# A two-layer transformer block on one core: the attention batches' side work placed by a table, score tiles in four banks, modulation in quarter columns

## Chip, cores and metric

One Trainium2 chip, one of its cores. The metric is the device time of one execution in microseconds (us), the median of three runs. Besides there is one profiled execution with its trace. TensorE's granted clock is given as a share of 2.4 GHz.

## What is computed

Two layers on `x` of 4 batches x 256 tokens x 256 features, float32. Each layer is modulated attention, then a modulated expert layer. The part that the change touches:

```python
x = L0_attn_x
mod = (_silu(L0_c) @ L0_wmod).reshape(L0_c.shape[0], 6, 1, -1)      # (4, 256) @ (256, 1536)
sa, ca, ga, sb, cb, gb = (mod[:, 0], mod[:, 1], mod[:, 2], mod[:, 3], mod[:, 4], mod[:, 5])
ga = (2 * (ga >= 0) - 1) * jnp.maximum(jnp.abs(ga), 0.25)
gb = (2 * (gb >= 0) - 1) * jnp.maximum(jnp.abs(gb), 0.25)
h = _layernorm(x, axis=-1) * (1 + ca) + sa
x = x + ga * _L0_attn_ref(h, L0_attn_q_w, L0_attn_kv_w, L0_attn_c_w)
h = _layernorm(x, axis=-1) * (1 + cb) + sb
x = x + gb * _L0_ffn_ref(h, ...)
```

The attention has 16 heads of 16 features (4 heads of keys and values in layer 0, 16 in layer 1), rotated queries and keys, a causal mask and a softmax:

```python
logits = jnp.einsum('bhqd,bhkd->bhqk', q, k_ctx) / math.sqrt(dk) + mask
out = jnp.einsum('bhqk,bhkd->bhqd', jax.nn.softmax(logits, axis=-1), v_ctx)
return out.transpose(0, 2, 1, 3).reshape(Bx, Tx, D_MODEL) @ c_w.T
```

Layer 0's expert layer runs all 8 experts and a shared one, layer 1's gathers rows for the two experts that each token chose.

## The kernel before, in words

`plan()` writes one list of jobs by hand. Each engine goes through the same list in order and does its part of each job, so the list is the order of every engine's queue. A job names the PSUM banks (8 of 128 x 512 float32) that it uses; `before[n]` holds the jobs that had these banks last, and TensorE waits until the engine that empties them is done (`done_...`). Jobs without banks of their own take the next one of a ring.

The stages: a prologue (loads, modulation, normalization and projection of batch 0), attention of layer 0, experts of layer 0, attention of layer 1, dense tiles and expert blocks of layer 1.

Jobs of the prologue and of attention, with (layer, batch, ...) behind them:

- `mod L i`: a third (512 columns) of the modulation on TensorE (L959), copied by VectorE (L1516) to `modr`. `mt L half`: its shifts and scales transposed to `modT`; with `half` 1 VectorE also makes the gates (L1527 to L1530), which SyncE stores and loads again spread over all partitions (`save_gates`, `spread_gates`).
- `st`, `ln`: statistics by VectorE, 1/std by GpSimd, normalization by VectorE (L1539). `xT`: transposes (L975) and ScalarE's modulated copy `hT`.
- `qk`, `rope`, `copies`: projection of queries and keys for 128 tokens (L985), rotation and splitting in three bf16 parts by VectorE (L1558 to L1571), copies of the parts by GpSimd (L1903 to L1910). `v`: projection of values.
- `stq`, `stk`: eight heads of queries or keys transposed (L994) and copied by ScalarE (L1229). I call them stacks.
- `mx0`, `mx1`: scores of four heads (first 128 tokens) or two (second 128) for the maxima of the rows (L1008, L1013), reduced by VectorE (L1577); 4 and 8 jobs to a batch, numbered 0 to 11. `mp`: the maxima split in three bf16 parts. `mT`: these transposed (L1021).
- `T L b u`: unit u of 8 to a batch, two heads: transposed scores less the maxima (L1037, L1043, L1046), and ScalarE's exponential (L1311) into one of four buffers `pr`.
- `pv L b q`: values of units 2q and 2q + 1, and the sums (L1064). Two of them make a group, for which VectorE takes reciprocal and product (L1598, L1599). `op`: output projection (L1073), added to `x` by VectorE with new statistics.

In `attention(L)` unit u uses banks u % 2 and u % 2 + 1, so bank 1 is in every unit; `pv` has bank 3 or 4 by group; the other jobs go round in banks 5, 6, 7. `beside()` puts work for batch b + 1 and b + 2 after each unit, at two places per unit (`first`: before a `pv` that may follow the unit; then after it). It spreads the stacks over units 0 to 2 and the maxima over units 2 to 6:

```python
            steps = [[("stq", 0, 0)], [("stq", 0, 1)],
                     [("stk", 0, i) for i in range(nk)], [("stq", 1, 0)],
                     [("stq", 1, 1), 0], [("stk", 1, i) for i in range(nk)],
                     [1, 2], [3], [4, 5], [6], [7, 8], [9], [10, 11], [], ["mT"], []]
```

## Time and profile before

| | |
|---|---|
| median of 3 runs | 706.42 us (704.33 to 709.43) |
| profiled execution | 707.01 us, span 705.2 us |
| TensorE busy, mean clock | 635.5 us (90%), 0.968 |
| VectorE, ScalarE, GpSimd busy | 486.2, 350.0, 288.0 us |

The profiled execution's own time is 1.8 us over the span from its first to its last instruction. Busy time of TensorE counts the pipelined ends of matmuls. A stretch is a piece of the span between two times, a group is all instructions of one line, engine and form; "idle before" is the time that the engine stood before them, with what ended it.

### The profile page before, as it was taken

Reading aid. Unit: us, or ns where it says so; the run is one execution under the profiler, and the core shown is the slowest. Engines: PE = TensorE matmul, PEld = TensorE weight load, DVE = VectorE, ACT = ScalarE, POOL = GpSimd, SP = SyncE. Lnnn points to the kernel's source line nnn. Section 1 sums busy time; section 2 is a strip of 40 time slices with the busy share of each in tenths; the row PEclk is TensorE's granted clock in tenths of the full one; section 3 lists DMA queues with packets and bytes.
Section 4 is the critical chain, followed back from the end, with each engine's and each line's share of the span. In section 5 each row is a group of like instructions: output and inputs, shape, how many; then the busy total and the mean of one; then the engine's idle time right before and its main releaser. Section 6 shows DMA issues by size and latency. Waiting matters only on the chain.

```text
span 705.2 us, 13635 instructions
## 1 busy us (share of the span) xinstructions
PE 635.5 (90%) x5008; PEld 516.9 (73%) x5008; DVE 486.2 (69%) x948; ACT 350.0 (50%) x613; POOL 288.0 (41%) x356
## 2 busy tenths in 40 slices
PE   7978989879999989999889798889897999999994
PEld 4456757658888767787758476677776899999994
DVE  3787676477665678567666756665795788888883
ACT  2343624345554443743718374434563556665652
POOL 2341220015444266334314342010255677777743
PEclk9989999989999999999989999999998999999998
DMA  8517000000000000000520000039565766776750
GB/s 294 155 46 331 2 2 1 2 1 2 1 1 0 1 1 1 1 1 0 198 88 17 1 17 1 17 110 374 197 210 212 248 198 187 183 197 198 202 129 6
DMA packets 22643, 67.61 MB, mean 96 GB/s; under 512 B 4782, under 2 KB 9278, under 8 KB 22066
## 3 DMA queue, kind: packets, MB, share of 16 engines
q0 software_dynamic: 9952, 31.01, 15.3%
q1 hardware_dynamic: 12626, 35.72, 14.4%
q8 instruction: 42, 0.69, 0.4%
q14 instruction: 23, 0.19, 0.1%
HBM read 50.97 MB, written 16.66 MB: 96 GB/s over the span
## 4 chain that ended last, share of the span: by engine, by line
PE 35%; DVE 17%; DMA 5%; issue 4%; ACT 4%; POOL 1%; SPq 0%; POOLq 0%; DVEq 0%; ACTq 0%
PE psum L1201 10%; PE psum L1099 4%; DVE gate_up L1805 3%; PE psum L1174 3%; PE psum L1064 3%; DMA lora_rows_dram<-lora_rows_out 3%; PE psum L985 2%; PE psum L1116 2%; DVE hidden_split L1821 2%; DVE lora_b_split L1782 1%; PE psum L994 1%; DVE arena L1598 1%; ACT arena L1229 1%; PE psum L1073 1%; PE psum L1206 1%
## 5 line engine op out<-in xcount | busy, mean ns | idle before, releaser
L1099 PE MATMUL psum<-hT_split,wgu_split 128*128 128x512 f32 x408 | 103.2, 403 | 1.6 <-issue 1.3
L1311 ACT ACTIVATE arena<-psum 128x768 f32<-128x768 f32 x64 | 51.8, 809 | 77.1 <-PE psum L1046 76.9
L1099 PEld LDWEIGHTS psum<-hT_split,wgu_split 128*128 128x128 f32 x408 | 76.1, 192 | 17.9 <-issue 2.4
L1229 ACT ACTIVATE arena<-psum 96x1024 bf16<-96x1024 bf16 (+4 forms) x80 | 62.6, 810 | 38.7 <-PE psum L985 24.6
L1930 POOL TENSOR_TENSOR wgu_split<-expert_weights,wgu_split 128x512 fp32r<-128x512 f32 (+1 forms) x34 | 43.8, 1290 | 91.3 <-ACT wgu_split L1347 91.3
L1201 PE MATMUL psum<-down_wide_high,hidden_split 128*128 128x320 f32 x322 | 74.8, 319 | 0.2 <-DVE hidden_split L1821 0.2
L1577 DVE TENSOR_REDUCE arena<-psum 128x2 f32<-128x512 f32 (+1 forms) x96 | 60.9, 679 | 19.3 <-PE psum L1013 19.1
L1116 PE MATMUL psum<-wd_split,hidden_split 128*128 128x256 f32 (+1 forms) x408 | 59.6, 296 | 1.0 <-DVE hidden_split L1695 1.0
L1064 PE MATMUL psum<-arena 128*32 128x256 f32 (+1 forms) x1024 | 50.6, 340 | 5.7 <-ACT arena L1311 5.7
L1903 POOL COPY arena<-arena 128x512 bf16<-128x512 bf16 x16 | 9.9, 618 | 111.9 <-DVE arena L1571 111.9
L1116 PEld LDWEIGHTS psum<-wd_split,hidden_split 128*128 128x128 f32 (+1 forms) x408 | 53.1, 191 | 2.8 <-issue 2.0
L1043 PE MATMUL psum<-arena 96*128 96x256 bf16 (+1 forms) x256 | 54.9, 252 | 0.0
L1046 PE MATMUL psum<-arena 66*128 66x256 bf16 (+1 forms) x256 | 54.8, 252 | 0.0
L1201 PEld LDWEIGHTS psum<-down_wide_high,hidden_split 128*128 128x128 f32 x322 | 52.2, 188 | 0.5 <-issue 0.5
L1201 PE MATMUL psum<-down_wide_low,hidden_split 128*128 128x320 f32 x161 | 49.7, 309 | 0.0
L1174 PE MATMUL psum<-lora_b_split,lora_rows_split 128*128 x184 | 48.1, 385 | 1.1 <-DVE lora_rows_split L1794 1.1
L1064 PEld LDWEIGHTS psum<-arena 128*32 128x32 f32 x1024 | 29.7, 113 | 23.0 <-ACT arena L1311 6.2
L2007 POOL DMA_INDIRECT out_x<-expert_out,block_target x23 | 37.9, 1647 | 19.4 <-DVE expert_out L1835 11.3
L1695 DVE TENSOR_TENSOR hidden_split<-arena,hidden_split 128x512 fp32r<-128x512 f32 (+1 forms) x34 | 26.9, 791 | 27.3 <-ACT hidden_split L1368 27.3
L1598 DVE RECIPROCAL arena<-psum 128x256 f32<-128x256 f32 x16 | 28.1, 1754 | 23.3 <-PE psum L1064 23.3
L1008 PE MATMUL psum<-arena,c_identb 128*128 128x256 bf16 (+1 forms) x96 | 30.9, 322 | 14.4 <-DVE arena L1577 13.3
L1037 PE MATMUL psum<-arena,c_identb 128*128 128x256 bf16 x128 | 35.9, 280 | 8.2 <-ACT arena L1229 5.7
(217 smaller groups left out, 1520.0 us busy)
## 6 DMA issues: line engine op xcount, KB each, us to landing
expert_weights<-in_wgu SPq DMA_DIRECT2D x1, 4224.0 KB, 13.6
lora_rows_dram<-lora_rows_out SPq DMA_DIRECT2D x8, 512.0 KB, 5.2
lora_b<-in_wb SPq DMA_DIRECT2D x8, 448.0 KB, 4.4
gate_rows_dram<-base_rows_out SPq DMA_DIRECT2D x8, 448.0 KB, 4.9
up_rows_dram<-base_rows_out SPq DMA_DIRECT2D x7, 448.0 KB, 2.9
expert_weights<-in_wmod SPq DMA_DIRECT2D x6, 512.0 KB, 7.1
expert_weights<-in_wd SPq DMA_DIRECT2D x1, 2176.0 KB, 18.4
expert_weights<-in_wbase SPq DMA_DIRECT2D x1, 1792.0 KB, 10.1
```

What stands on the lines that cost most here:

```text
L1043: mm(o, kT[0:NPART * HD, slot(L, b), h * NKV[L] // NH, kc * P:(kc + 1) * P], qT[0:NPART * HD, slot(L, b), h, S - nq:S], start=False, stop= ...
L1046: last = mm(o, small["msel"][:, h, :], mT[:, slot(L, b), S - nq:S], start=False, stop=i == 1, skip_group_check=True)
L1064: last = mm(pb[rows, (part + 1) * S - nq:(part + 1) * S], w, pr[n % 4][:, at:at + nq], start=q % 2 == 0 and part == 0 and kc == 0, stop=q ...
L1099: last = mm(pb, wgs[:, n % 2, w, c, int(kind == "u"), :], hTs[:, d, c, :], start=t == 0, stop=t == len(terms) - 1)
L1116: last = mm(pt[:, banks[t // TB], t % TB * D:(t % TB + 1) * D], h0s[0:rows0(i), n % 2, d, t * P:(t + 1) * P], wd0s[0:rows0(i), n % 2, w, : ...
L1174: last = mm(pt[:, 2 * g + q, 0:IH1], xas[:, d, g, :], wbb[:, :, :, :].rearrange("p e g n -> p (e g n)")[:, bass.ds(expert[i % 4] * (2 * I1 ...
L1201: last = mm(pb[:, 0:D + R1], hks[:, d, c, :], down_wide[w][:, c, lo:lo + D + R1], start=c == 0 and n == 0, stop=c == IC1 - 1 and n == 2)
L1229: nc.scalar.activation(dst, src, ACT.Copy).then_inc(done[kind], 1)
L1311: nc.scalar.activation(pr[n % 4], src, ACT.Exp, scale=SCALE).then_inc(done[kind], 1)
L1577: vec.tensor_reduce(mx[:, slot(L, b), j, i * nh:(i + 1) * nh], pb.rearrange("p (h k) -> p h k", h=nh), AX, ALU.max).then_inc(done[kind], 1)
L1930: gp.tensor_tensor(wgs[:, n % 2, 1, :, :, 0:nr], wgu0[:, :, :, i * P:i * P + nr], wgs[:, n % 2, 0, :, :, 0:nr].bitcast(F32), ALU.subtract)\
L2007: gp.indirect_dma_start(acc, bass.IndirectOffsetOnAxis(ap=block_to[:, i:i + 1], axis=0), yst[:, i % 2, :], None, bounds_check=NT * P - 1, ...
```

## The change

Three things. The fixed rule of `beside()` gives way to a table `ORDER`: for each layer and each of 64 half units (batch, unit, first or second place) a string of jobs. `op` of batches 0 to 2, `v` and `mT` are in it too; statistics now stand right ahead of the normalization. Units use banks 0, 1 and 2, 3 in turn, all value products bank 4. The modulation is computed in quarters: each third of 512 columns as four times 128 columns, each on a group of 32 columns of the array, with the four rows of `silu(c)` padded by zeros to 32 (GpSimd clears them, ScalarE waits for it); the result is 128 x 128 in place of 4 x 512, the transposes are one and two of 128 x 128 in place of four of 4 x 128 each, and the gates are worked on as 128 x 2 x 128. They are stored in four pieces.

```diff
+ORDER = [
+    [
+        'stq 1 0 0; stq 1 0 1; stq 1 1 0; stq 1 1 1; stk 1 0 0; stk 1 1 0; mx 1 0; mx 1 1; mx 1 2; mx 1 3; mx 1 4; mx 1 5; mx 1 6; mx 1 7; mx 1 8; norm 2',
+        'mx 1 9',
...
+    [
+        'stq 1 0 0; stq 1 0 1; stk 1 0 0; stk 1 0 1; norm 2; xT 2; norm 3',
...
     def beside(L, b, u, first):
...
+        for item in ORDER[L][NH * b + 2 * u + 1 - first].split("; "):
+            if not item:
+                continue
+            kind, *key = item.split()
+            t, *rest = (int(v) for v in key)
+            if kind == "v":
+                values(L, t)
+            elif kind == "norm":
+                if L == 0:
+                    job("st", t, banks=[])
+                norm(L, ATT, t)
+            elif kind == "xT":
+                job("xT", L, ATT, t)
+            elif kind == "q":
+                queries(L, t, *rest)
+            elif kind == "mx":
+                i, = rest
+                job("mx0", L, t, i) if i < NH // 4 else job("mx1", L, t, i - NH // 4)
+                seen[L, t] = seen.get((L, t), 0) + 1
+                if seen[L, t] == NMX:
+                    job("mp", L, t, banks=[])
+            else:
+                job(kind, L, t, *rest)
...
-                job("T", L, b, u, banks=[u % 2, u % 2 + 1])
+                job("T", L, b, u, banks=[u % 2 * 2, u % 2 * 2 + 1])
                 beside(L, b, u, True)
             if g and u % 2 == 0:
                 b2, q2 = (g - 2) // units, (g - 2) % units // 2
-                job("pv", L, b2, q2, banks=[3 + q2 // 2])
+                job("pv", L, b2, q2, banks=[4])
             if b < B:
-                if u == 1 and b > 0:
-                    job("op", L, b - 1)
                 beside(L, b, u, False)
...
                     for c in range(DC):
-                        last = mm(pb[0:B, :], scT[:, L, c, :], wmod[:, L, c, i * 512:(i + 1) * 512],
-                                  start=c == 0, stop=c == DC - 1)
+                        for j in range(4):
+                            last = mm(pb[MW * j:MW * (j + 1), 0:P], scT[:, L, c, :],
+                                      wmod[:, L, c, i * 512 + j * P:i * 512 + (j + 1) * P],
+                                      start=c == 0, stop=c == DC - 1, skip_group_check=True)
...
-                    vec.tensor_copy(modr[L][0:B, i * 512:(i + 1) * 512], pb[0:B, :]).then_inc(done[kind], 1)
+                    vec.tensor_copy(modr[L][:, i, :], pb[:, 0:P]).then_inc(done[kind], 1)
```

What stands on TensorE in layer 0's batch 0, right behind unit 0 (a unit is one row L1037 with 128x2x128, one with 128x256 and four L1043/L1046 rows after each; L994 are stacks, L1008 and L1013 scores for maxima). Before:

```order
L1037 MATMUL psum<-arena,c_identb 128x2x128
...
L994 MATMUL psum<-c_identb,arena 96x128 x20
L1037 MATMUL psum<-arena,c_identb 128x2x128
...
L994 MATMUL psum<-c_identb,arena 96x128 x8
L1008 MATMUL psum<-arena,c_identb 128x512
L1013 MATMUL psum<-arena 128x128 x4
L1064 MATMUL psum<-arena 32x256 x4
```

In the changed kernel the same lines are L1173, L1130, L1144 and L1149:

```order
L1130 MATMUL psum<-c_identb,arena 96x128 x40
L1144 MATMUL psum<-arena,c_identb 128x512
L1149 MATMUL psum<-arena 128x128 x4
...
L1144 MATMUL psum<-arena,c_identb 128x2x128
L1149 MATMUL psum<-arena 128x256 x2
...
L1173 MATMUL psum<-arena,c_identb 128x2x128
L1179 MATMUL psum<-arena 128x256
L1182 MATMUL psum<-arena 128x256
```

Before, unit 1 comes first and unit 2 after two and a half stacks; now all six stacks (40 transposes) and ten products for maxima stand ahead of unit 1.

On TensorE in layer 1's batch 0, from behind unit 0, with the semaphores that are waited for (`done_T` is the exponential, `xn_ready` the normalization). Before, with the units' inner rows left out:

```order
L994 MATMUL psum<-c_identb,arena 96x128 [waits stack_ready,ld_identb,done_mT]
L994 MATMUL psum<-c_identb,arena 96x128 x7
L994 MATMUL psum<-c_identb,arena 96x128 [waits stack_ready,ld_identb,done_g]
...
L1037 MATMUL psum<-arena,c_identb 128x2x128 [waits done_wb,done_T]
L1043 MATMUL psum<-arena 128x256
...
L994 MATMUL psum<-c_identb,arena 96x128 [waits stack_ready,ld_identb,done_u]
...
L994 MATMUL psum<-c_identb,arena 96x128 [waits stack_ready,ld_identb,done_stq]
```

In the changed kernel (L1111 are the transposes `xT` of batch 2):

```order
L1130 MATMUL psum<-c_identb,arena 96x128 [waits stack_ready,ld_identb,done_mT]
L1130 MATMUL psum<-c_identb,arena 96x128 x7
L1130 MATMUL psum<-c_identb,arena 96x128 [waits stack_ready,ld_identb,done_g]
...
L1130 MATMUL psum<-c_identb,arena 96x128 [waits stack_ready,ld_identb,done_u]
...
L1130 MATMUL psum<-c_identb,arena 96x128 [waits stack_ready,ld_identb,done_stq]
...
L1111 MATMUL psum<-c_identf,xn 128x128 [waits xn_ready,ld_identf,done_stq]
L1111 MATMUL psum<-c_identf,xn 128x128 x3
L1173 MATMUL psum<-arena,c_identb 128x2x128 [waits done_wb,done_dn0]
```

The other two stacks of queries moved behind unit 1, and the transposes that wait for batch 2's normalization moved ahead of it.

The value products (L1064, now L1200) on TensorE at the end of batch 0 of layer 0, first product of the second group. Before:

```order
L1008 MATMUL psum<-arena,c_identb 128x2x128 [waits done_mx1]
L1013 MATMUL psum<-arena 128x256 x2
...
L1064 MATMUL psum<-arena 32x256 [waits done_T,done_mT]
L1064 MATMUL psum<-arena 32x256 x3
...
L985 MATMUL psum<-attention0_weights,hT 128x320 [waits ld_wqkv0,done_xT,done_mx1]
...
L1037 MATMUL psum<-arena,c_identb 128x2x128 [waits done_T]
```

In the changed kernel:

```order
L1173 MATMUL psum<-arena,c_identb 128x2x128 [waits done_T]
...
L1144 MATMUL psum<-arena,c_identb 128x2x128 [waits done_qk]
L1149 MATMUL psum<-arena 128x256 x2
L1200 MATMUL psum<-arena 32x256 [waits done_T,done_pv]
L1200 MATMUL psum<-arena 32x256 x3
...
L1173 MATMUL psum<-arena,c_identb 128x2x128 [waits done_T]
```

The first product of a group now also waits for `done_pv`, VectorE's work on the group before.

## Rows read from the trace of the kernel before

**Rows 1.** Stretches: start:end, length, then each engine's busy us (instructions), PEclk, DMA, GB/s.

```profile
0.00:39.70 39.70, 33.51 (x192) 18.79 (x192) 24.27 (x58) 12.11 (x27) 10.38 (x30) 0.96 0.64 200
...
39.70:72.30 32.60, 25.57 (x291) 19.59 (x290) 26.20 (x61) 14.57 (x21) 9.95 (x20) 0.90 0.51 204
72.30:103.40 31.10, 27.60 (x325) 21.20 (x324) 21.46 (x47) 13.90 (x23) 6.37 (x16) 0.95 0.01 1
103.40:128.70 25.30, 23.22 (x314) 18.29 (x315) 14.98 (x27) 12.24 (x19) 3.21 (x8) 1.00 0.01 2
128.70:151.30 22.60, 17.39 (x230) 13.42 (x230) 14.44 (x52) 10.09 (x18) 1.66 (x3) 1.00 0.01 1
338.00:373.50 35.50, 30.14 (x321) 21.86 (x320) 23.87 (x48) 16.88 (x25) 10.05 (x18) 0.90 0.40 142
373.50:409.80 36.30, 31.35 (x350) 22.93 (x348) 23.63 (x42) 19.81 (x31) 13.77 (x20) 0.95 0.03 9
409.80:437.70 27.90, 25.69 (x338) 20.29 (x340) 16.84 (x29) 17.97 (x28) 11.32 (x14) 1.00 0.04 11
437.70:460.20 22.50, 17.74 (x234) 13.74 (x228) 13.88 (x55) 9.45 (x18) 1.01 (x2) 1.00 0.04 13
```

**Rows 2.** Waits of TensorE, whole run: who <- for whom: us in total, times, longest.

```profile
PE psum L1008 <- DVE arena L1577: 13.3, 10, 1.8
...
PEld psum L1037 <- ACT arena L1311: 10.3, 14, 1.3
...
PE psum L1037 <- ACT arena L1229: 5.7, 5, 1.1
...
PEld psum L1064 <- issue: 5.1, 22, 0.4
```

**Rows 3.** Costliest groups: line, engine, operation, count | busy us, mean ns | idle before.

```profile
L1311 ACT ACTIVATE arena<-psum 128x768 f32<-128x768 f32 x64 | 51.8, 809 | 77.1 <-PE psum L1046 76.9
...
L1577 DVE TENSOR_REDUCE arena<-psum 128x2 f32<-128x512 f32 (+1 forms) x96 | 60.9, 679 | 19.3 <-PE psum L1013 19.1
...
L1598 DVE RECIPROCAL arena<-psum 128x256 f32<-128x256 f32 x16 | 28.1, 1754 | 23.3 <-PE psum L1064 23.3
```

**Rows 4.** Timeline of TensorE, layer 0, batch 3: start us, length us, what [idle before].

```profile
132.56 1.97 PE L1073 MATMUL psum<-attention_weights,arena 128*128 128x256 f32 x8 [1.42 <-DVE arena L1599]
...
136.79 0.28 PE L1037 MATMUL psum<-arena,c_identb 128*128 128x256 bf16 x1
...
137.71 0.60 PE L975 MATMUL psum<-c_identf,xn 128*128 128x128 f32 x4
...
140.30 1.51 PE L1064 MATMUL psum<-arena 128*32 128x256 f32 x32
```

**Rows 5.** Timeline of the first 28 us, and one rotation of layer 0 as a stretch.

```profile
7.15 1.88 PE L959 MATMUL psum<-expert_weights,silu_cT 128*4 128x512 f32 x4 [1.40 <-DMA expert_weights<-in_wmod]
...
9.07 0.68 DVE L1516 COPY expert_weights<-psum 4x512 f32<-4x512 f32 x1 [1.62 <-PE psum L959]
...
10.31 0.17 DVE L1521 COPY modT<-psum 128x16 f32<-128x16 f32 x1 [0.56 <-PE psum L966]
...
27.31 0.67 DVE L1527 SCALAR_TENSOR_TENSOR resid_tmp<-expert_weights 4x512 f32<-4x512 f32 x1
...
15.00:17.95 2.95, 2.95 (x15) 1.70 (x14) 2.60 (x7) 1.29 (x6) 0.04 (x1) 0.96 1.12 282
```

**Rows 6.** Layer 0, batch 0: its first stretch, and GpSimd's last copy of tile 1.

```profile
39.70:47.00 7.30, 3.79 (x35) 2.99 (x34) 6.76 (x19) 3.40 (x4) 4.17 (x9) 0.69 0.01 3
...
48.82 0.75 POOL L1910 TENSOR_TENSOR arena<-arena 128x64 bf16<-128x64 f32 x1
```

**Rows 7.** Layer 1, batch 0: VectorE's normalization, and a stretch with one rotation.

```profile
345.84 0.73 DVE L1539 TENSOR_SCALAR xn<-x_resid,mean_var,rstd 128x256 f32<-128x256 f32 x2 [1.10 <-POOL rstd L1849]
...
353.80:357.80 4.00, 2.90 (x48) 1.97 (x45) 3.68 (x8) 0.90 (x2) 0.02 (x1) 1.00 0.78 279
```

129 lines of the change are left out of this document (88 added, 41 removed), and 63 rows, old and new, of the table ORDER.

## The prediction, made before the changed kernel was run

> **What bounds the kernel now.** I read the table of stretches first, because attention is some 234 us of a 705 us span and everything else (expert layers, dense tiles, blocks) keeps its order of work. Each attention layer is four batches; a stretch in [rows 1] runs from one batch's first exponential to the next one's. The reader is to see TensorE's busy time against the length and the clock. Multiply busy time by granted clock and there is the work that TensorE would have at full speed: in layer 0 25.57 x 0.90 = 23.0, 26.2, 23.2 and 17.4 us for batches 0 to 3, 89.8 of 111.6 us; in layer 1 27.1, 29.8, 25.7 and 17.7, 100.3 of 122.2 us. So 43.7 us are idle time or half clock. No engine is full: VectorE, the next, has 21.5 of 31.1 us in batch 1 of layer 0.
>
> Then the list of waits, for who holds TensorE up [rows 2]. The first weight load of a score unit (L1037) waits for the exponential of the unit before (L1311), which shares bank 1 with it: 10.3 us in 14 waits. The score products whose row maxima VectorE takes (L1008) wait for those maxima (L1577): 13.3 us in 10 waits, since three banks go round. The first unit of a batch waits for ScalarE to copy the transposed maxima: 5.7 us in 5 waits, 1.1 each. One exponential lasts 809 ns, one maximum takes 60.9 / 96 = 0.63 us, a reciprocal 1.75 us [rows 3]. At full clock a score unit takes TensorE 137.71 - 136.79 = 0.92 us, the products with the values of two units 1.5 us, and the output product waited 1.42 us for VectorE because it stood right behind the values [rows 4].
>
> **Modulation in quarters.** Six times, two matmuls of 512 columns on a stationary matrix of 4 columns (1.88 us, [rows 5]) become eight of 128 columns on 32-column groups of the array. No row shows it. Nearest is the product with the values: 32 records on such groups in 1.51 us [rows 4], of 192 columns on average; 16 records of 128 columns give 1.51 x 16/32 x 128/192 = 0.50 us. Bounds: 1.88 / 4 = 0.47, and 1.88 if the groups do not run beside each other. I take 0.50, a gain of 1.4. Only the first lies on the path, between the weights' landing and the first transposed rows; the others end long before somebody needs them. VectorE's copy goes from 4x512 (0.68 us) to 128x128; between 0.17 (128x16) and 0.68, by size 0.29 us, a gain of 0.39 on the engine. The transposes save 0.1. So the first projections come 1.4 + 0.4 + 0.1 = 1.9 us earlier. VectorE has 24.3 us of work in the first 39.7, and it is full from the gate operations at 27.31 on [rows 1, 5], so what it saves there is saved on the path: the gate operations on 4x512 (first one 0.67 us) halve in size, 0.5 to 1.0 us, taken 0.8; two more copies 0.8. Layer 0's first unit starts at 39.8 - 3.5 = 36.3, and the rotations behind it 3.9 us earlier. The added wait (a small memset) costs 0.1. Gates go out in four stores for one; nobody waits for them until the first output product, tens of us on.
>
> The Trainium skill, TensorEngine Tiling (Array Packing), Key Properties, says that changing the tiling mode drains TensorE, which speaks against this part. The trace has a number near it: before the value products the weight load sat 5.1 us in 22 gaps, 0.23 us each, for nothing that the profile shows [rows 2]. Twelve more changes would cost 2.8 us of TensorE. All on the path, that would make my sum 691 instead of 688; as only the first chunk is on it, I leave 0.2 us and do not change the sum.
>
> **Four banks for scores.** A unit now waits for the exponential of the unit two before. That one has ended in every case where another 0.92 us unit stands between, so the 10.3 us of waits go, and so does most of the 1.1 us per batch before the first unit, which now has a stack transpose behind the transposed maxima. What is late next is the exponential itself for the value products: they stand behind the next unit, 0.92 us against 0.81 us plus latency, so up to 0.2 us each.
>
> **One bank for values.** A batch has two groups of two value products. The first product of a group now waits for VectorE's reciprocal and multiplication of the group before, 1.75 + 0.42 us; between them TensorE has two units, 1.84 us. Where VectorE is free that is about 0.5 us, in 15 groups; where other work stands between (batches 0 to 2) nothing. Queued behind that wait: every following unit. I count 0.5 us twice in each batch 3.
>
> **Order, batch by batch.** Costs of TensorE in the sums below: the work from [rows 1] plus what is moved in, less what is moved out, plus waits that I find by following both queues (maxima 0.63 us; a rotation of queries and keys, seven operations, 2.7 us in layer 0 and 3.7 in layer 1 [rows 5, 7]).
> Layer 0, batch 0. All six stacks and ten maxima now stand ahead of unit 1. The second tile's copies by GpSimd end at 48.82 + 0.75 = 49.6 [rows 6], now 45.7 by the 3.9 above; before, unit 1, a stack and part of unit 2 stood in that hole, now nothing does. Transposes and the four copies of ScalarE give the first maximum's product at 48.8; the tenth needs the bank of the seventh, 48.8 + 0.5 + 7 x 0.63 = 53.7; unit 1 at 54.1. The rest (seven units 6.4, three value products 4.5, and two projections, two transposes, three stacks and smaller things for the remainder of the 23.0) is 18 us with a wait of 1 us for the maxima behind two rotations. Batch 1 starts at 72.1, with the low clock that the thin stretch before shows (0.69, [rows 6]) 72.4, against 71.2 (unit 0 of batch 1 starts 1.1 us before its exponential): 1.2 us lost, prologue's gain included.
> Batch 1: work 26.2, less 0.5 (transpose) and 0.3 (stacks carried in and out), waits 0.9: 26.3 against 31.1, 4.8 gained. VectorE has 21.5 in it and fits.
> Batch 2: 23.2 less 0.9 carried in, waits 0.8: 23.1 against 25.3, 2.2 gained.
> Batch 3: 17.4 + 1.5: 18.9 against 22.6, 3.7 gained; the output product no longer stands behind the value product.
> Layer 1, batch 0: the transpose of batch 2's rows stands ahead of unit 1 and needs VectorE's normalization at 345.84 + 0.73 = 346.6; the four stacks ahead of it, 0.5 us each behind a unit that ends at 339, are done near 341.4 [rows 7]. TensorE stands for 5.2 us where it had two units and two stacks. It is 3.5 us behind, some of it at half clock, and gets 2 to 3 back from later waits: 1.5 lost.
> Batch 1: 29.8 less 1.8 (output product moved to batch 2) less 0.5, waits 1.7: 29.2 against 36.3, 7.1 gained. Batch 2: 25.7 + 0.8: 26.5 against 27.9, 1.4 gained. Batch 3: 17.7 + 1.8 (an output product more) + 1.3: 20.8 against 22.5, 1.7 gained.
> Also in it: statistics now stand right ahead of the normalization, so VectorE waits about 1.15 us for GpSimd twice in layer 0. In batch 0 TensorE has units to do meanwhile, so nothing.
>
> Sum: layer 0 -1.2 + 4.8 + 2.2 + 3.7 = 9.5; layer 1 -1.5 + 7.1 + 1.4 + 1.7 = 8.7; together 18.2 us. The profiled execution took 707.0 us (span 705.2 and 1.8 around it): 688.8. It stands 0.6 above the median of 706.4, so 688.
>
> **Rivals.** (a) Value bank decides, slower. VectorE works in order; if the reciprocal stands behind a rotation or maxima, each of 15 groups holds up all units. To end 1% slower, 18.2 + 7.1 = 25.3 us are needed, 1.7 us a group, which is VectorE some 2 to 3 us behind on average at the end of a group, one rotation. At a full layer 1 rotation (3.7 us, less the 1.84 of units) it is 2 us more each, 30 us: 719. For: VectorE is over two thirds busy. Against: the rotation stands mostly behind the reciprocal in the new order. 5%.
> (b) Batch 0's clump costs more. Between 39.7 and 47 us the clock was 0.69 [rows 6]; 12 us of thin work in layer 0 and 5 of none in layer 1 can keep TensorE at half clock into the units, up to 4 us each, and the waits in batches 1 to 3 be twice what I count: 9 us less gain, 697 to 700. 20%.
> (c) The waits only move. Three banks still go round for maxima; if VectorE's pace sets the batches as before, only bank 1's 10.3 us less the value bank's waits remain, about 3 us: 703. Or the score banks don't get free as the order says. 7%.
> (d) Nearly all idle time goes: of 43.7 us and the prologue's 3.5, three in five: 678. For: the moved maxima come out of the queues' sums nearly without waits. 15%.
>
> **The numbers.** My forecast, 682 to 694, 53%. Range: the cases from 677 to 700 leave out (a), (c), half of (d)'s low side. 1%, 7 us, is about what a measurement of this kernel tells from none. Faster by more: forecast, (d) and most of (b), 84%; within: (c) and the rest of (b), 11%; slower 5%.
>
> **What would show it.** Right: the waits of L1037's successor for the exponential near zero; first unit of layer 0 at about 36; batches 1 of 31.1 and 36.3 us near 26 and 29; batches 0 not shorter; stretches outside attention unchanged. Wrong: value products waiting for the reciprocal over 1 us, a granted clock under 0.9 in batch 1, VectorE waiting less yet TensorE idle as before.

## The result and the profile after

The changed kernel took 700.33 us (median of 7 runs, 698.59 to 701.43) against 706.42 us: ratio 0.9911, 95% interval 0.9888 to 0.9933. By the ratio it is faster by 6.3 us (0.9%). The forecast of 688.0 was 12 us too low, and its range from 677 to 700 ends just short of the result. The profiled execution has a span of 698.3 us where before had 705.2.

The table of stretches of the changed kernel answers to [rows 1] (length, busy us and instructions of TensorE, its weight loads, VectorE, ScalarE and GpSimd, granted clock, DMA share, GB/s). From the second row on each runs from a batch's first exponential to the next batch's; the fifth and the last end at the layer's last exponential.

```profile
0.00:36.20 36.20, 26.10 (x259) 19.49 (x260) 22.25 (x60) 13.09 (x27) 10.53 (x31) 0.93 0.70 220
37.30:76.70 39.40, 30.15 (x301) 23.02 (x302) 26.78 (x60) 16.82 (x25) 13.19 (x28) 0.76 0.41 168
76.70:103.10 26.40, 26.29 (x318) 20.34 (x317) 19.88 (x37) 12.94 (x21) 4.51 (x12) 0.95 0.01 2
103.10:125.40 22.30, 21.99 (x294) 17.38 (x291) 15.85 (x30) 10.64 (x17) 1.87 (x4) 1.00 0.01 1
125.40:146.10 20.70, 17.06 (x231) 13.44 (x230) 13.57 (x51) 9.29 (x17) 0.92 (x2) 1.00 0.01 2
334.90:372.90 38.00, 31.32 (x339) 23.51 (x337) 24.46 (x49) 20.04 (x29) 13.15 (x24) 0.91 0.37 133
372.90:404.30 31.40, 27.86 (x328) 20.86 (x327) 22.13 (x34) 18.62 (x31) 12.86 (x18) 0.93 0.01 2
404.30:429.80 25.50, 25.50 (x318) 20.09 (x316) 14.93 (x26) 16.05 (x25) 8.23 (x8) 0.95 0.04 12
429.80:451.90 22.10, 19.56 (x243) 15.36 (x242) 15.65 (x57) 8.51 (x17) 1.94 (x4) 0.99 0.08 26
```

The reader is to see two kinds of batch. In batches 1 and 2 of layer 0 and batch 2 of layer 1 TensorE is busy nearly all the time (25.50 of 25.50 us in the last): the waits are gone, and what is left to win is the granted clock and the work itself. Both batches 0 are longer than before. In layer 0 the clock is lower too (0.76 where before had 0.90 [rows 1]); in layer 1 it is 0.91 where before had 0.90, so there a low clock is no difference from before, though it can still be a cost that the forecast left out.

Lengths between first exponentials, worked out in the same way for all kernels from their traces (us; b3 to the last exponential, "rest" from there to the span's end; the row "forecast" is before less the terms of the prediction). Starts are read to a tenth, so a length can be 0.1 off. The labels are those of the experiments below:

```
                     start   L0b0  b1    b2    b3    layer-0  L1b0  b1    b2    b3    rest   span
                     to exp.                         experts
before               40.9    31.4  31.1  25.3  21.8  188.7    34.3  36.3  27.9  21.7  245.8  705.2
forecast             37.3    36.2  26.3  23.1  18.1  188.7    35.8  29.2  26.5  20.0  245.8
changed              37.3    39.4  26.4  22.3  20.7  188.8    38.0  31.4  25.5  22.1  246.4  698.3
e1 quarters only     37.5    31.1  31.1  25.4  21.7  186.9    33.9  36.7  27.8  21.7  246.3  700.1
e2 banks only        40.0    31.7  31.1  25.4  21.0  188.0    33.6  36.8  27.5  21.0  246.1  702.2
e3 no quarters       39.1    39.8  26.4  22.4  20.6  188.8    38.0  31.3  25.6  22.1  246.0  700.1
e4 old banks         38.3    40.2  26.4  24.9  21.8  186.9    38.6  30.7  29.6  22.6  246.6  706.6
e5 maxima early      37.5    38.7  25.2  22.3  20.6  188.1    37.6  29.7  24.6  22.0  245.6  691.9
e6 router late       37.6    39.6  25.2  22.3  17.3  194.8    37.8  31.3  25.4  20.1  248.2  699.6
e7 transpose late    38.2    39.5  25.2  22.3  20.7  188.0    36.9  31.3  25.8  22.1  247.1  697.1
e8 L0b0 spread       38.1    39.3  29.8  22.3  20.7  188.0    37.6  31.3  25.4  22.1  247.1  701.7
e9 output early      37.6    39.1  27.1  22.4  20.0  187.9    37.5  29.6  24.6  21.3  246.6  693.7
e10 behind two       38.6    38.6  25.1  22.4  20.6  188.0    33.5  31.3  24.4  22.0  247.8  692.3
e11 units first      37.7    33.8  25.9  22.3  20.7  188.1    37.6  29.7  24.6  22.0  245.9  688.3
e12 all              37.3    34.9  25.9  22.3  20.1  188.9    33.5  29.6  24.7  21.3  246.9  685.4
e13 router early     37.6    34.4  27.4  22.4  20.3  186.8    33.5  29.7  24.6  21.9  246.8  685.4
e14 filler           37.6    36.9  26.2  22.3  20.6  188.6    35.0  31.3  25.4  22.1  248.5  694.5
```

A batch with the same order of work mostly agrees within 0.3 us between kernels. There are three exceptions to keep in mind. The way to the first exponential and the layer-0 experts differ by 1 to 2 us without cause in the change (with the quarters the start lies between 37.3 and 38.6, without them between 39.1 and 40.9). And a batch whose first microseconds fall at half clock is 1.2 to 2 us longer: batch 1 of layer 0 takes 26.4 us in the changed kernel, where the granted clock over its first 2.5 us is 0.50, and 25.2 in e7, where it is 1.00, with the same order of work in it. A profile is also one execution: that of e11 is the fastest of its five, 4.4 us below their median.

The list of TensorE's waits in the changed kernel (who <- for whom: us in total, times, longest) answers to [rows 2]:

```profile
PE psum L1157 <- DVE arena L1643: 9.4, 5, 3.5
...
PE psum L1111 <- DVE xn L1677: 8.5, 4, 5.1
PE psum L1130 <- POOL arena L2050: 8.1, 5, 3.6
...
PE psum L1200 <- ACT arena L1448: 6.7, 2, 4.0
...
PEld psum L1144 <- DVE arena L1715: 1.8, 6, 0.4
...
PE psum L1200 <- DVE arena L1738: 0.4, 1, 0.4
```

Units (L1173) no longer wait for exponentials, and the maxima's products (L1144) hardly for VectorE; the old 13.3 and 10.3 us are gone. In their place stand the transposed maxima (L1157) behind VectorE, the transpose of normalized rows (L1111), the stacks (L1130) behind GpSimd's copies, and two value products (L1200) behind an exponential. The single value bank cost 0.4 us. Three of the costliest groups keep their price [rows 3]:

```profile
L1448 ACT ACTIVATE arena<-psum 128x768 f32<-128x768 f32 x64 | 51.9, 811 | 62.0 <-PE psum L1182 61.4
...
L1715 DVE TENSOR_REDUCE arena<-psum 128x2 f32<-128x512 f32 (+1 forms) x96 | 61.6, 684 | 15.4 <-PE psum L1149 14.6
...
L1737 DVE RECIPROCAL arena<-psum 128x256 f32<-128x256 f32 x16 | 28.1, 1758 | 37.6 <-PE psum L1200 37.6
```

TensorE in batch 0 of layer 0, changed kernel, timeline (start, length, what, [idle before]); unit 0 stands at 35.39, unit 1 at 54.65, unit 0 of batch 1 at 74.72:

```profile
40.87 1.06 PE L1130 MATMUL psum<-c_identb,arena 128*96 128x128 bf16 x8 [3.62 <-POOL arena L2050]
...
44.50 2.83 PE L1130 MATMUL psum<-c_identb,arena 128*96 128x128 bf16 x24 [1.20 <-POOL arena L2050]
48.16 0.59 PE L1144 MATMUL psum<-arena,c_identb 128*128 128x512 bf16 x1 [0.83 <-ACT arena L1366]
...
54.65 0.27 PE L1173 MATMUL psum<-arena,c_identb 128*128 128x256 bf16 x1
...
70.43 0.62 PE L1130 MATMUL psum<-c_identb,arena 128*96 128x128 bf16 x8 [0.88 <-POOL arena L2050]
73.25 0.39 PE L1157 MATMUL psum<-c_identb,arena 128*66 128x128 bf16 x2 [2.21 <-DVE arena L1643]
...
74.72 0.42 PE L1173 MATMUL psum<-arena,c_identb 128*128 128x256 bf16 x1
```

And VectorE there, at the batch's end: the last maximum (L1715) stands right behind the second rotation (which ends with L1709), and the four operations that prepare the maxima for the transpose follow it.

```profile
70.68 0.33 DVE L1709 CAST arena<-arena 128x320 bf16<-128x320 f32 x1
70.92 0.68 DVE L1715 TENSOR_REDUCE arena<-psum 128x2 f32<-128x512 f32 x1
...
72.55 0.56 DVE L1643 TENSOR_TENSOR arena<-arena 128x32 bf16<-128x32 f32 x1
```

### The profile page after: what moved, and what is told of

Read it like the earlier page. It is cut to its first block, busy times and chain, and to the rows that moved or that the text cites. A ratio compares the mean times of both kernels' runs of the same rounds, so it can differ in the third digit from the quotient of the medians.

```text
span 698.3 us, 13711 instructions
## 1 busy us (share of the span) xinstructions
PE 634.0 (91%) x5070; PEld 523.2 (75%) x5070; DVE 485.8 (70%) x948; ACT 350.9 (50%) x613; POOL 290.7 (42%) x357
## 4 chain that ended last, share of the span: by engine, by line
PE 40%; DVE 16%; DMA 4%; ACT 3%; issue 3%; POOL 1%; SPq 0%; POOLq 0%; DVEq 0%; ACTq 0%
PE psum L1337 10%; PE psum L1235 4%; DVE gate_up L1944 3%; PE psum L1200 3%; PE psum L1310 3%; PE psum L1121 3%; DMA lora_rows_dram<-lora_rows_out 2%; PE psum L1252 2%; DVE lora_b_split L1921 2%; DVE hidden_split L1960 2%; PE psum L1182 1%; PE psum L1179 1%; PE psum L1130 1%; PE psum L1149 1%; PE psum L1173 1%
## 5 line engine op out<-in xcount | busy, mean ns | idle before, releaser
L1448 ACT ACTIVATE arena<-psum 128x768 f32<-128x768 f32 x64 | 51.9, 811 | 62.0 <-PE psum L1182 61.4
L1715 DVE TENSOR_REDUCE arena<-psum 128x2 f32<-128x512 f32 (+1 forms) x96 | 61.6, 684 | 15.4 <-PE psum L1149 14.6
L1200 PE MATMUL psum<-arena 128*32 128x256 f32 (+1 forms) x1024 | 51.7, 345 | 7.2 <-ACT arena L1448 6.7
L1200 PEld LDWEIGHTS psum<-arena 128*32 128x32 f32 x1024 | 30.1, 115 | 25.0 <-ACT arena L1448 7.9
L1987 POOL TENSOR_SCALAR var_eps<-mean_var 128x2 f32<-128x2 f32 x16 | 3.9, 245 | 106.9 <-DVE mean_var L1620 106.9
L2147 POOL DMA_INDIRECT out_x<-expert_out,block_target x23 | 38.0, 1653 | 19.5 <-DVE expert_out L1974 11.4
L1819 DVE TENSOR_TENSOR arena<-arena,psum 128x512 f32<-128x512 f32 (+1 forms) x34 | 23.2, 683 | 27.1 <-PE psum L1235 13.3
## 6 DMA issues: line engine op xcount, KB each, us to landing
expert_weights<-in_wd SPq DMA_DIRECT2D x1, 2176.0 KB, 18.3
```

Source lines behind the costliest of these rows:

```text
L1200: last = mm(pb[rows, (part + 1) * S - nq:(part + 1) * S], w, pr[n % 4][:, at:at + nq], start=q % 2 == 0 and part == 0 and kc == 0, stop=q ...
L1448: nc.scalar.activation(pr[n % 4], src, ACT.Exp, scale=SCALE).then_inc(done[kind], 1)
L1715: vec.tensor_reduce(mx[:, slot(L, b), j, i * nh:(i + 1) * nh], pb.rearrange("p (h k) -> p h k", h=nh), AX, ALU.max).then_inc(done[kind], 1)
L2147: gp.indirect_dma_start(acc, bass.IndirectOffsetOnAxis(ap=block_to[:, i:i + 1], axis=0), yst[:, i % 2, :], None, bounds_check=NT * P - 1, ...
```

## Experiments

Fourteen kernels ran, each timed in five rounds beside the kernel before. Times below are the ratio to before, and that ratio times 706.42. Intervals are 0.2 to 0.4% wide to each side, so some 3 us between two kernels is the least that the times alone can tell; smaller statements rest on the lengths of the batches. The first four take the change apart, the next four test one explanation each of a batch that missed its forecast, and e9 to e14 build on what those said.

**e1: modulation in quarters alone**, on the kernel before (its order and banks).

> The kernel before with modulation in quarters and nothing else. Theory A (the forecast's prologue term is right and is kept to the end): 3.5 us less than before, 703.0 by the median of 706.4, and the first exponential near 37.3 instead of 40.9. Rival: the time won is waited away later (the weights or a queue set the first batches): within 1 us of before, while the first exponential is still early.

Ratio 0.9965 (0.9946 to 0.9984), 703.9 us. The first exponential comes at 37.5, 3.4 us earlier, and all batches are within 0.5 us of before. The time falls by 2.5 us with an interval of 1.3 to each side, which holds the 3.5 of theory A. The gain is shown, its size less well: with all 16 profiles the start is 37.3 to 38.6 with the quarters and 39.1 to 40.9 without them, 2.2 us apart on average. Its rows in the changed kernel, first chunk of 16 matmuls, VectorE's copy of it, and the first transposed rows (before: 1.88 us, 0.68 us, 10.31 [rows 5]):

```profile
6.37 0.65 PE L1094 MATMUL psum<-expert_weights,silu_cT 128*32 128x128 f32 x16 [0.96 <-DMA expert_weights<-in_wmod]
...
7.74 0.28 DVE L1653 COPY expert_weights<-psum 128x128 f32<-128x128 f32 x1
...
8.51 0.17 DVE L1659 COPY modT<-psum 128x16 f32<-128x16 f32 x1 [0.48 <-PE psum L1102]
```

**e2: banks alone**, on the kernel before.

```
-                job("T", L, b, u, banks=[u % 2, u % 2 + 1])
+                job("T", L, b, u, banks=[u % 2 * 2, u % 2 * 2 + 1])
-                job("pv", L, b2, q2, banks=[3 + q2 // 2])
+                job("pv", L, b2, q2, banks=[4])
```

> The kernel before with four banks for scores and one for values, old order, old modulation. Theory A (the exponential held the units 10.3 us, 1.1 us a batch besides, and one bank for values costs 0.5 us at most where it costs): 4 to 8 us less than before. Rival B (units' waits only move to the maxima, which set the pace of the old order): 0 to 2 us less. Rival C (the single bank for values stops TensorE): slower by 3 us or more, with TensorE's value products waiting for the multiplication by the reciprocal.

Ratio 1.0006 (0.9985 to 1.0028), 706.8 us: rival B. Batch 1 of layer 0 is 31.1 us as before. TensorE's waits of e2, whole run:

```profile
PE psum L1008 <- DVE arena L1577: 13.3, 10, 1.8
...
PEld psum L1037 <- ACT arena L1311: 6.4, 5, 1.3
...
PE psum L1037 <- ACT arena L1229: 5.7, 5, 1.1
```

The wait for the maxima is 13.3 us, to the tenth what it was [rows 2], and the weight loads' wait for exponentials went from 10.3 us in 14 waits to 6.4 in 5. Those 5 stay with four banks, so they are no waits for a bank. They are the pauses before the first unit of a batch, which the matmuls' list has once more as 5 waits of 1.14 us for ScalarE's copy of the transposed maxima. In the kernel before, at the start of batch 1 of layer 0 (timeline of weight loads and matmuls):

```profile
71.15 0.10 PEld L1037 LDWEIGHTS psum<-arena,c_identb 128*128 128x128 bf16 x1 [1.27 <-ACT arena L1311]
71.18 0.27 PE L1037 MATMUL psum<-arena,c_identb 128*128 128x256 bf16 x1 [1.14 <-ACT arena L1229]
```

The shared bank thus held weight loads for 3.9 us, and the matmuls themselves for less. Before, whole run:

```profile
PE psum L1037 <- ACT arena L1311: 2.0, 3, 0.9
```

In e2 this row is gone, and each batch 3 is 0.7 us shorter; the times show nothing of it. In the old order four banks were worth next to nothing, since TensorE's own wait for them was 2.0 us and the maxima's bank went on holding it for 13.3.

**e3: the changed kernel without quarters.**

> The changed kernel with the old modulation; order and banks are the new ones. Theory A (terms add): 3.5 us more than the changed kernel, about 2.6 us less than before. Rival: the late start was covered in the new batch 0 by the wait for GpSimd's copies (both start from the projections, so it should not be): within 1 us of the changed kernel.

Ratio 0.9972 (0.9947 to 0.9996), 704.4 us, 4.3 more than the changed kernel (1.8 by the profiled spans): the terms add, within what the times can tell. Order and banks together are thus worth only some 2 us (0.3 to 3.7 by the interval), where the forecast had 14.7 (18.2 less 3.5).

**e4: the changed kernel with the old banks** (the diff of e2 the other way round).

> The changed kernel with three banks for scores (two neighbours share one) and two for values, order and modulation new. Theory A: units wait for exponentials again, 56 times possible, 0.2 to 1 us where the unit before stands right ahead: 8 to 15 us more than the changed kernel, so slower than before. Rival B (VectorE and ScalarE set the pace of the new order as well): less than 3 us more.

Ratio 1.009 (1.0057 to 1.0123), 712.8 us: theory A, 12.7 us over the changed kernel (8.3 by the profiled spans) and slower than before. Its waits show units behind exponentials again:

```profile
PE psum L1173 <- ACT arena L1448: 10.6, 16, 1.5
```

So the new order needs the new banks, and the banks give nothing without the order. The largest losses lie where TensorE had been full: batch 2 is about 2.5 us longer in layer 0 and 4.1 us in layer 1. Batch 1 of layer 0 keeps its 26.4 us with the old banks, so there the order alone earned the gain.

**e5: the last maxima ahead of the rotations.** Each batch's twelve maxima products are jobs mx, a rotation belongs to job q.

```
 layer 0, batch 0:
-        'mx 1 11',                         (beside unit 6)
+        'mx 1 11',                         (beside unit 2)
 layer 1, batch 1:
-        'mx 2 11; q 3 1',
-        'mx 2 2',
+        'mx 2 11; mx 2 2; mx 2 3; q 3 1',
+        '',
-        'stq 3 0 0; mx 2 3',
+        'stq 3 0 0',
```

> The changed kernel with the last maxima of batch 1 (layer 0) and the last two of batch 2 (layer 1) ahead of the second rotation on VectorE. In the changed kernel the transposed maxima wait for VectorE 2.21 us at 73.25 and 3.54 us at 401.27, each followed by TensorE at half clock for 2 to 4 us. Theory A (VectorE's order decides: the last maximum stands behind a rotation): both waits under 0.5 us, 4 to 6 us less than the changed kernel. Rival B (the rotation's copies and stacks are late next, so the wait moves by one step): 1 to 2 us less.

Ratio 0.9875 (0.9832 to 0.9917), 697.6 us; the profiled span is 6.4 us shorter. In layer 1 theory A holds: the wait of 3.54 us for the transposed maxima is gone, batches 1 and 2 are 1.7 and 0.9 us shorter. In layer 0 rival B holds: the transposed maxima no longer wait, but the stack transpose ahead of them waits 2.38 us for GpSimd's copies of the rotation, which was late too, and batch 0 gains only 0.7. TensorE in e5 there:

```profile
72.09 0.69 PE L1130 MATMUL psum<-c_identb,arena 128*96 128x128 bf16 x8 [2.38 <-POOL arena L2050]
72.57 0.42 PE L1157 MATMUL psum<-c_identb,arena 128*66 128x128 bf16 x2
```

**e6: router products of batch 3 one unit later.**

```
-                if u == 5 + b2:
+                if u == 6 + b2:
                     job("rt", L, b2)
```

> The changed kernel with the two router products of batch 3 each one unit later, so that on ScalarE the sigmoid no longer stands ahead of the last exponentials. In the changed kernel the last value products wait 4.03 us (layer 0) and 2.66 us (layer 1) for an exponential whose scores were ready 3 us before. Theory A: last exponential 3 us earlier in each layer, 4 to 6 us less than the changed kernel. Rival B (the router's result is what the next layer part waits for, so the wait moves to it): 0 to 2 us less, and the stretch from the last exponential to the expert layer's first work longer by what batch 3 gains.

Ratio 0.9938 (0.9911 to 0.9965), 702.0 us, not faster than the changed kernel (1.9 more, which the times can't tell from nothing): rival B. The last exponential of layer 0 comes 3.4 us earlier after the batch's start (17.3 against 20.7), and the expert layer's first work 0.4 us later (25.4 us after the batch's start against 25.0). TensorE now waits for the weights of the second router, which VectorE makes:

```profile
149.95 0.39 PE L1225 MATMUL psum<-c_identb,w_parts 128*66 128x128 bf16 x2 [4.54 <-DVE w_parts L1643]
```

That settled how batch 3 is to be read. Here is its end in the changed kernel, from the timelines of VectorE, ScalarE, TensorE and GpSimd, in order of time:

```profile
141.99 0.68 DVE L1626 TENSOR_TENSOR resid_tmp<-psum,arena 128x512 f32<-128x512 f32 x1
...
145.44 0.21 ACT L1456 ACTIVATE sig<-diff 128x6 f32<-128x6 f32 x1 [4.99 <-DVE diff L1776]
...
146.08 0.79 ACT L1448 ACTIVATE arena<-psum 128x768 f32<-128x768 f32 x1
146.19 1.35 DVE L1790 TENSOR_SCALAR comb<-c_iota,top_index_f,sig 128x8 f32<-128x8 f32 x1
146.25 2.50 POOL L2070 TENSOR_TENSOR wgu_split<-expert_weights,wgu_split 128x512 fp32r<-128x512 f32 x2 [0.68 <-ACT wgu_split L1484]
...
146.92 2.29 PE L1200 MATMUL psum<-arena 128*32 128x256 f32 x32 [4.03 <-ACT arena L1448]
...
150.26 0.40 PE L1225 MATMUL psum<-c_identb,w_parts 128*66 128x128 bf16 x2 [0.69 <-DVE w_parts L1643]
```

The last exponential (146.08) stands on ScalarE behind the sigmoid (145.44), which waits for VectorE. The 4.03 us of TensorE look like the place to win. But VectorE's chain, without a gap from the reciprocal at 135.09, runs on to 150.1 in any case, and the expert layer needs its end.

**e7: transpose of batch 2's rows behind unit 1, layer 1, batch 0.**

```
-        'stq 1 0 0; stq 1 0 1; stk 1 0 0; stk 1 0 1; norm 2; xT 2; norm 3',
+        'stq 1 0 0; stq 1 0 1; stk 1 0 0; stk 1 0 1; norm 2; norm 3',
-        'mx 1 0',
+        'xT 2; mx 1 0',
```

> The changed kernel with the transpose of batch 2's rows in layer 1, batch 0, behind unit 1 instead of ahead of it. In the changed kernel TensorE stands 5.1 us for the normalized rows and then runs at half clock to about 353. Theory A: unit 1 at 341.5 instead of 344, batch 0 of layer 1 shorter by 2 to 4 us, the time 2 to 4 us less. Rival B (rotations and maxima on VectorE set that batch's end, units only fill holes): batch 0 the same within 0.7 us.

Ratio 0.9917 (0.9885 to 0.9949), 700.6 us, as the changed kernel; batch 0 of layer 1 is 1.1 us shorter, between the two theories. Unit 1 came at 336.67 and filled one unit's time; TensorE then still stood 3.71 us for the same normalization and was at half clock behind it.

**e8: batch 0 of layer 0 spread as before.**

```
-        'stq 1 0 0; stq 1 0 1; stq 1 1 0; ... mx 1 7; mx 1 8; norm 2',
...
+        'norm 2', '', 'stq 1 0 0', 'stq 1 0 1; stk 1 0 0', 'stq 1 1 0; mx 1 0',
+        'stq 1 1 1; mx 1 1; xT 2', 'stk 1 1 0; mx 1 2; q 2 0', 'mx 1 3',
+        'norm 3; mx 1 4; mx 1 5', 'mx 1 6', 'mx 1 7; mx 1 8', 'mx 1 9',
+        'mx 1 10; mx 1 11', 'xT 3; q 2 1',
```

> The changed kernel with layer 0, batch 0, in the order of before (stacks and maxima spread over units 1 to 7), the pieces that the new order carries in put at its end. Theory A (clump and half clock there cost what they seem to: 39.4 us against 31.4 before): batch 0 of layer 0 at 32 to 34 us with the extra work in it, 5 to 7 us less than the changed kernel. Rival B (what the clump does early comes back as waits in batch 1, as before): batch 1 longer by 3 to 5, total within 2 us of the changed kernel.

Ratio 0.9941 (0.9911 to 0.9971), 702.3 us, and batch 0 stayed at 39.3 us. The holes at the head are smaller (one of 2.41 us is left, and the granted clock is 0.50 from 37.3 to 47.5), but others came: the normalization that is carried in stood on VectorE ahead of maxima and waited 1.81 us for GpSimd, so TensorE waited for a bank, and the clock was 0.50 from 61.2 to 71.4. Batch 1 is 29.8 us, 3.4 longer, which is what rival B had forecast for it. The row is TensorE's longest hole in batch 0.

```profile
61.72 0.40 PE L1144 MATMUL psum<-arena,c_identb 128*128 128x256 bf16 x1 [2.69 <-DVE arena L1715]
```

This run does not tell the clump's price, since it took some holes away and made others; it shows that a batch 0 of 39 us can be had by quite another order. e11 is the cleaner one.

**e9: e5, and the output product of batch 2 early in batch 3** (job op 2 beside unit 2 instead of units 5 and 4).

> The kernel with the maxima early (696.6 by its ratio), and batch 2's output product three units earlier in batch 3 of layer 0 and two in layer 1. The run with the router late showed that the end of batch 3 is VectorE's chain of the two routers, not the last exponential. Theory A: the product's residual, sums and statistics (some 2.2 us on VectorE from 141.99 in the changed kernel) stand ahead of the second router; where VectorE is idle (124 to 135) they cost nothing, so the expert layer starts 2 us earlier in layer 0 and the dense part 2 us earlier in layer 1: 3 to 4 us less. Rival B (transposed rows and router product on TensorE come later by what the output product takes there, 1.97 us): within 1 us.

Ratio 0.9873 (0.9853 to 0.9893), 697.4 us, as e5: rival B by the time. Batch 3 is 0.6 and 0.7 us shorter, the expert layer starts 24.4 us after the batch instead of 25.0. TensorE's value products moved back by the 1.97 us of the output product, so VectorE's reciprocal, with both routers queued behind it, started as much later.

**e10: e5, and the transpose behind units 1 and 2 in layer 1, batch 0.**

```
-        'stq 1 0 0; stq 1 0 1; stk 1 0 0; stk 1 0 1; norm 2; xT 2; norm 3',
+        'stq 1 0 0; stq 1 0 1; stk 1 0 0; stk 1 0 1; norm 2; norm 3',
-        'q 2 0; stq 1 1 0; stq 1 1 1; stk 1 1 0',
-        'stk 1 1 1; mx 1 1',
+        '',
+        'xT 2; q 2 0; stq 1 1 0; stq 1 1 1; stk 1 1 0; stk 1 1 1; mx 1 1',
```

> The kernel with the maxima early, and in batch 0 of layer 1 the transpose of batch 2's rows behind units 1 and 2, the first value products and the first maximum's product. With it behind unit 1 alone TensorE still stood 3.71 us there and ran at half clock after. Theory A (TensorE's hole and low clock cost the batch): no wait for the normalized rows, batch 0 of layer 1 3 us shorter than 37.6. Rival B (the queue of copies on ScalarE, 4.37 us behind the transpose and the projection, and VectorE's rotation set the batch): 0 to 1 us.

Ratio 0.9827 (0.9807 to 0.9846), 694.2 us: theory A. The batch is 33.5 us, 4.1 less than in e5. The transpose waits for nothing and TensorE stays at the full level through the batch, as the stretch's granted clock shows (0.91 in the changed kernel):

```profile
340.75 0.63 PE L1111 MATMUL psum<-c_identf,xn 128*128 128x128 f32 x4
...
333.30:366.80 33.50, 29.06 (x339) 21.56 (x337) 24.13 (x49) 19.74 (x30) 13.14 (x24) 1.00 0.41 151
```

**e11: e5, and units 1 and 2 between the stacks in layer 0, batch 0.**

```
-        'stq 1 0 0; stq 1 0 1; stq 1 1 0; ... mx 1 7; mx 1 8; norm 2',
-        'mx 1 9', 'mx 1 10', '', 'mx 1 11', '', '', 'xT 2', 'norm 3', 'q 2 0',
...
+        'norm 2', '', 'stq 1 0 0; stq 1 0 1; stk 1 0 0', '',
+        'stq 1 1 0; stq 1 1 1; stk 1 1 0; mx 1 0; mx 1 1; mx 1 2',
+        'xT 2; mx 1 3; mx 1 4', 'mx 1 5; mx 1 6; q 2 0', 'mx 1 7; mx 1 8',
+        'norm 3; mx 1 9; mx 1 10', 'mx 1 11',
```

> The kernel with the maxima early, and in batch 0 of layer 0 unit 1 ahead of the first stacks, unit 2 ahead of the second ones, the first normalization at the batch's head and the first rotation two units earlier. Theory A (the empty TensorE between unit 0 and the stacks, 5.6 us, and the wait for GpSimd's copies at the batch's end, 2.4 us, are what batch 0 loses): batch 0 at 34 to 35 us instead of 38.7, 4 us less in all. Rival B (half clock stays whatever stands in the hole, since it is as long as GpSimd's copies last): 1 us less at most.

Ratio 0.9845 (0.9826 to 0.9864), 695.5 us, 2.1 under e5, which the times alone can't tell from nothing. The span is 3.6 us under e5's, but it is that of e11's fastest execution. The batch is 33.8 us, 4.9 less than in e5: theory A, and it is 34.9 and 34.4 in the profiles of e12 and e13, which keep this order. The granted clock between 36.2 and 43.5 is still 0.50, so rival B is right for the first microseconds; from 43.5 to 55 it is 0.95 where the changed kernel had 0.63.

**e12: e5, e9, e10 and e11 together.**

> All of these together. Theory A (terms add, they lie in different stretches): 3.5 + 3 + 4 less than the kernel with the maxima early, 686 to 687, the size of the forecast for the changed kernel. Rival B: only part comes, 691 to 694.

Ratio 0.9749 (0.9732 to 0.9766), 688.7 us, 11.4 us less than the changed kernel. Batch lengths are those of the single runs within 1.1 us: the terms add. Against e5 it is 8.9 us, where the expectation had 10.5.

**e13: e12 with each router one unit earlier** (u == 4 + b2).

> The kernel with all repairs (687.9), with each router product of batch 3 one unit earlier, so that on VectorE the first router stands ahead of the reciprocal of the second value group instead of behind it. With the output product early the chain from that reciprocal to the second router's weights took 12.6 us on VectorE (137.64 to 150.27) without a gap over 0.2, right behind 1.7 us of idle time. Theory A (this chain sets the end of batch 3): the chain starts 2 us earlier in each layer and the expert layer with it, 2 to 4 us less in all. Rival B (the single value bank: the reciprocal comes 5 us later, so the third value group and the units behind it wait, and the chain is as late as before): within 1 us or slower.

Ratio 0.9694 (0.9658 to 0.973), 684.8 us, the fastest kernel here: 15 us less than the changed one, 22 less than before. The expert layer of layer 0 starts 22.9 us after its batch 3 begins, where e12 had 24.4, so 1.5 us of theory A are shown there. In layer 1 nothing came, and the two profiled spans are equal (685.4); that e13 beats e12 rests on the times alone, whose intervals touch. What the expert layer gained in the profile, batch 1 of layer 0 gave back: it is 1.5 us longer, with a granted clock of 0.70 over its first 2.5 us where e12 had 1.00. The routers' chain on VectorE now ends at 142.3, 2.4 us before the expert layer's first product. So in e13 the chain no longer sets that start: TensorE's last value product, which waits 1.64 us for an exponential and starts at 142.91, stands ahead of it. Rival B's wait is there and small: TensorE waits 1.8 us in 3 waits for the value bank, longest 1.2.

**e14: extra matmuls in TensorE's holes, changed kernel.** The job runs a count of matmuls on the identity, in the value bank; 34, 10 and 8 ahead of stq 1 0 0, stq 1 1 0 and mx 1 0 in layer 0, 44 ahead of xT 2 in layer 1.

> The changed kernel with extra matmuls of 128 columns (results unused) in TensorE's holes at the head of both batches 0: 34, 10 and 8 ahead of the first stacks, the second stacks and the first maximum of layer 0 (holes of 3.62, 1.20 and 0.83 us), 44 ahead of the transpose in layer 1 (hole of 5.1 us). Theory A (low clock behind the holes is a cost of its own, since stacks and units that follow ran at half clock): stacks and units at 0.27 instead of 0.42 us a record, batch 0 shorter by 1 to 2 us in layer 0 and by 2 to 3 in layer 1, 3 to 5 us less in all. Rival B (the other engines' queues set both batches; TensorE at half clock only waits less): within 1 us of the changed kernel, the waits longer by what the clock gives.

Ratio 0.9882 (0.9846 to 0.9918), 698.1 us, 2.0 under the changed kernel, which the times alone can't tell from nothing; the span is 3.8 us shorter. The batches with the fillers are 36.9 and 35.0 us, 2.5 and 3.0 less, though TensorE did more work. Stretches of e14, head of both batches, then the changed kernel's for the first two:

```profile
36.20:43.50 7.30, 5.55 (x68) 5.01 (x67) 6.75 (x18) 2.79 (x4) 4.74 (x10) 0.81 0.00 0
43.50:55.00 11.50, 8.88 (x92) 6.08 (x90) 7.26 (x15) 4.18 (x6) 1.21 (x3) 1.00 0.72 287
...
345.00:355.00 10.00, 10.00 (x137) 7.24 (x135) 8.79 (x14) 5.41 (x7) 3.11 (x6) 1.00 0.49 181
```

```profile
36.20:43.50 7.30, 3.20 (x23) 2.40 (x21) 6.72 (x19) 2.34 (x4) 5.10 (x11) 0.50 0.00 0
43.50:55.00 11.50, 9.39 (x66) 6.75 (x67) 6.00 (x10) 3.76 (x5) 0.85 (x2) 0.63 0.80 314
```

Low clock is a cost of its own here: the order of work on all other engines is the same, and what followed the holes went at the full level.

## Why the prediction was wrong

The forecast took 18.2 us off the span; the profile has 6.9 less. Its sum of batches failed in five terms, and the table of lengths shows where the missing 11.3 us are: batch 0 of layer 0 3.2, its batch 3 2.6, batches 0, 1 and 3 of layer 1 2.2, 2.2 and 2.1, 0.7 outside of attention, 0.1 batch 1 of layer 0; the two batches 2 gave 1.8 more than forecast.

**Prologue: right in its steps, its size partly luck.** 3.5 us forecast, 3.6 in the profile, 3.4 in e1, but 1.8 between e3 and the changed kernel, and 2.2 on average over all profiles. A chunk took 0.65 us, not 0.50, the copy 0.28 as taken, and the first transposed rows came 1.8 us earlier for 1.9. The Trainium skill (TensorEngine Tiling (Array Packing), Key Properties) says that changing the tiling mode drains TensorE. The trace shows no large price for it: a chunk is only 0.15 us over my estimate, and those that stand between full-array work show no idle time before them. The 2.8 us that the prediction set against it were worked out from other gaps (0.23 us each), and most of them would lie off the path, where e1 can't show them.

**Four banks: right in place, the waits misread.** The units' wait for exponentials is gone. But the prediction took 10.3 us in 14 waits for the price of the shared bank and added the 1.1 us per batch behind ScalarE's copy. Five of the 14, 6.4 us, are those same pauses counted again; the bank held weight loads for 3.9 us and matmuls for 2.0. That is most of why e2 gave nothing; the maxima's bank, with its 13.3 us as before, is the rest. e4 lost 12.7 us, since in the new order units stand closer to each other and the old banks then hold the matmuls for 10.6 us in 16 waits: the banks earn nothing by themselves, and the order needs them. The batches 1 and 2 came out within 1 us of the forecast in layer 0 because they were summed as a whole.

**One bank for values: right.** 0.4 us in all; rival (a) did not come.

**Layer 0, batch 0: the step that failed first.** Its head was right (unit 1 at 54.65 for 54.1). What failed is the term "18 us with a wait of 1 us for the maxima behind two rotations": unit 0 of batch 1 was to start 18.3 us after unit 1 and started 20.1 us after it (74.72 less 54.65), and its exponential came 2.0 us later still, not 1.1. The wait was 3.09 us (0.88 for GpSimd, 2.21 for the maxima), and what followed ran at half clock (0.42 for 0.27 us a matmul), for which the forecast had 0.3 us. I had followed VectorE's queue with a rotation at 2.7 us; behind another, with GpSimd copying beside it, the second took 3.7 (67.30 to 71.01). The head had its price as well, though it was forecast (the clock fell to half at 34.8, behind a wait of 2.96 us at the end of the prologue, and the holes of 3.62, 1.20 and 0.83 us kept it there until 51.9): e14 won 2.5 us by the clock alone, e11 4.9 by filling the holes with units.

**Layer 1, batch 0: the size of the clock.** The hole of 5.2 us was forecast and measured 5.08. "Gets 2 to 3 back from later waits: 1.5 lost" failed: 3.7 were lost. Behind the hole TensorE was busy without a gap at half clock until about 349, some 6.5 us of records that take 3.3 at the full level (the transpose, then two stretches of the changed kernel):

```profile
342.42 1.09 PE L1111 MATMUL psum<-c_identf,xn 128*128 128x128 f32 x4 [5.08 <-DVE xn L1677]
...
346.00:349.00 3.00, 3.00 (x13) 1.98 (x12) 0.69 (x1) 0.87 (x2) 0.00 (x0) 0.52 0.90 324
349.00:352.00 3.00, 3.00 (x41) 2.07 (x43) 1.12 (x3) 1.81 (x3) 0.00 (x0) 1.00 1.03 375
```

e14 (3.0 us back without another order) and e10 (4.1 back) show that this was it. Before had a stretch of half clock in this batch too (0.90 on average [rows 1]), with TensorE idle for part of it. Rival (b) named this mechanism with 697 to 700 at 20%, and is nearest to what came, though its doubled waits came in batch 1 of layer 1 alone; I held it for the less likely because I priced the hole by its length and not by what runs slowly behind it.

**Layer 1, batch 1.** 29.2 forecast, 31.4 measured, 29.7 in e5. Failed: "waits 1.7". The wait for the transposed maxima alone was 3.54 us, as two maxima stood behind the rotation on VectorE.

**Batches 3: the wrong end.** Here the forecast summed TensorE's work and its waits (18.9 and 20.8). The end is VectorE's: reciprocal, two routers and the splits, 15.0 us without a gap in the changed kernel and 12.6 in e9. e6 took the visible wait away and gained nothing; e13 moved the chain's start and gained 1.5 us in layer 0. There the chain ended 3.6 us sooner after the batch's start than in e9, and TensorE's value product came last. Before it was the same: TensorE's last value product waited 3.09 us for an exponential behind the sigmoid, and the router's chain ended at 154.5. Moving the output product away from the value product thus won no more than 1.1 us for the 3.7 booked; its residual stood on VectorE right ahead of the second router instead (141.99). Why layer 1's batch 3 gained nothing in e13 stays open.

## What to carry to other kernels

When waits are taken from a full schedule, add up each batch again for every engine with what now stands in its queue, and take the latest end; a sum of removed waits counts time that the next queue still holds. Price a hole in TensorE as its length plus what runs at half clock behind it, here another 2.5 to 3 us by e14 for the heads of both batches 0, and put ready units there rather than in front. And before a visible wait is mended, ask who needs its end: the largest wait of batch 3 cost nothing.
